# Stage seams: first loads moved, last rows stored slice by slice, mask kept

## The edit

- `front_stage`: the last gated rows are stored slice by slice, each after its own product, in place of four stores after the last one; the handover column `hp` is stored by ScalarE's queue and its transpose waits for one product less; the mask lies in a tensor kept for the next stage.
- `ssm_stage`: no load of the mask; block 1 of the rows is loaded by ScalarE's queue.
- `inner_stage`: rows first, then the identity; the input matrix in two halves with a semaphore each; TensorE waits for the halves, and for the small operands only at `x_proj`.
- `outer_stage`: the first block of `y` in four slices with a semaphore each; TensorE waits only for the constant that GpSimd sets. It also loads the identity, `wq`, `bq`, `bo` and the first three blocks of rows for `final_stage`, which no longer loads them.

```diff
@@ front_stage
+        msk = keep["msk"]
-            sp.wait_ge(h_te, 2)
-            sp.dma_start(hp_d[:, TAU:2 * TAU]..., ht[:]...).then_inc(out_d, 16)
-            store_xg(3)
+            for k in range(KD):
+                sp.wait_ge(prod, 1 + 7 * KD + k + 1)
+                sp.dma_start(xg_v[k, :, :, 3 * 64:4 * 64], xg[:, 1, k]).then_inc(stored, 16)
-            pe.wait_ge(prod, 1 + TILES)
+            pe.wait_ge(prod, 1 + TILES - 1)
             nc.tensor.transpose(pg[0:G, 0, 0:P], h[:], idn[:]).then_inc(h_tr, 1)
+            act.wait_ge(h_te, 2)
+            act.dma_start(hp_d[:, TAU:2 * TAU]..., ht[:]...).then_inc(out_d, 16)
@@ ssm_stage
-            sp.dma_start(msk[:], mask).then_inc(cst, 16)
             load(0)
-            load(1)
-            pool.wait_ge(cst, 17)
+            for g in range(GB):
+                act.dma_start(U[:, 1, g], xv[1, g]).then_inc(loaded[1], 16)
@@ inner_stage
+            sp.dma_start(x[:], xr[0]).then_inc(xin, 16)
             sp.dma_start(idn[:], ident).then_inc(idl, 16)
-            sp.dma_start(x[:], xr[0]).then_inc(xin, 16)
-            for t, v in ((win, ...), (cw, conv_w), (cb, conv_b), (xp, xp_t), (wd, dtw), (bd, dtb), (al, a_log), (isb, sel_b)):
+            for h in range(2):
+                cols = slice(h * DI // 2, (h + 1) * DI // 2)
+                sp.dma_start(win[:, :, cols], ...[:, :, cols]).then_inc(wnl[h], 16)
+            for t, v in ((cw, conv_w), (cb, conv_b), (al, a_log), (xp, xp_t), (wd, dtw), (bd, dtb), (isb, sel_b)):
+                if n == 0 and c % (CB // 2) == 0:
+                    pe.wait_ge(wnl[c // (CB // 2)], 17)
-                    if n == 0:
-                        pe.wait_ge(cst, 1 + 8 * 16)
+                if m == 0:
+                    pe.wait_ge(cst, 1 + 7 * 16)
@@ outer_stage
             def store(m):
+                if m:
+                    sp.wait_ge(q["st"], 1 + m * 16)
+                if 1 <= m <= 3:
+                    sp.dma_start(hand["x"][:, m - 1], xo[m - 1]).then_inc(q["fxl"], 16)
+                if m == 4:
+                    sp.dma_start(hand["wq"][:], ...).then_inc(q["fcl"], 16)
+                    for t, w in ((hand["idn"], ident), (hand["bq"], bq), (hand["bo"], bo)):
+                        sp.dma_start(t[:], w).then_inc(q["fcl"], 16)
-                load_y(0, 0, 0)
+                for k in range(CB // 2):
+                    sp.dma_start(y[:, 0, k:CB:CB // 2], yv[:, k:CB:CB // 2, 0:TB]).then_inc(q[f"yq{k}"], 16)
                 for k in range(CB // 2):
+                    if n == 0:
+                        pool.wait_ge(q[f"yq{k}"], 17)
                     nc.gpsimd.tensor_tensor(yh[:, k], y[:, v, k], y[:, v, k + CB // 2], ALU.add)...
-            pe.wait_ge(q["cst"], 1 + 16 * 5)
+            pe.wait_ge(q["mset"], 2)
@@ final_stage
-            sp.dma_start(idn[:], ident).then_inc(ldi, 16)
-            load_x(0)
-            sp.dma_start(wqs[:], w(wq)).then_inc(ldq, 16)
-            sp.dma_start(bqs[:], bq).then_inc(ldb, 16)
-            sp.dma_start(bor[:], bo).then_inc(ldc, 16)
-            load_x(1)
             sp.dma_start(rhs[:], w(rhs_t)).then_inc(ldr, 16)
             sp.dma_start(wos[:], w(wo_)).then_inc(ldo, 16)
-            load_x(2)
-            pe.wait_ge(ldi, 17)
-                pe.wait_ge(ldq, 17)
```

More of the change, by code:

```diff
@@ L94, in front_stage @@
         s = Scope(nc, ctx, "gp")
-        msk, idn = s.sb("msk", [P, P]), s.sb("idn", [P, P])
+        msk, idn = keep["msk"], s.sb("idn", [P, P])
         e0s = s.sb("e0s", [P, 1])
@@ L242, in _ @@
             sp.dma_start(hp_d.rearrange("(k p) t -> p k t", p=P)[:, :, 0:TAU], zero[:]).then_inc(out_d, 16)
-            sp.wait_ge(h_te, 2)
-            sp.dma_start(hp_d[:, TAU:2 * TAU].rearrange("(g c) t -> g c t", c=CH), ht[:].rearrange("g (c t) -> g c t", t=TAU)).then_inc(out_d, 16)
-            store_xg(3)
+            for k in range(KD):
+                sp.wait_ge(prod, 1 + 7 * KD + k + 1)
+                sp.dma_start(xg_v[k, :, :, 3 * 64:4 * 64], xg[:, 1, k]).then_inc(stored, 16)
             sp.wait_ge(out_d, 33)
@@ L440, in _ @@
             nc.scalar.copy(ht[:], pg[0:G, 0, 0:P]).then_inc(h_te, 1)
+            act.wait_ge(h_te, 2)
+            act.dma_start(hp_d[:, TAU:2 * TAU].rearrange("(g c) t -> g c t", c=CH), ht[:].rearrange("g (c t) -> g c t", t=TAU)).then_inc(out_d, 16)
             for q in range(3):
@@ L516, in _, with ssm_stage @@
             product(TILES - 1)
-def ssm_stage(nc, xgp, keep, hp_d, mask, ygp):
+def ssm_stage(nc, xgp, keep, hp_d, ygp):
     HB = G // GB
@@ L527, in ssm_stage @@
         s = Scope(nc, ctx, "ssm")
-        msk = s.sb("msk", [P, P])
+        msk = keep["msk"]
         U = s.sb("U", [P, NV, GB, CW])
@@ L540, in ssm_stage @@
         psb = s.ps("psb", [P, 2, GB, CW])
-        cst, toep = s.sem("cst"), s.sem("toep")
+        toep = s.sem("toep")
         loaded = [s.sem(f"loaded{v}") for v in range(NV)]
@@ L1678, in inner_stage @@
         ust = [s.sem("ust0"), s.sem("ust1")]
+        wnl = [s.sem("wnl0"), s.sem("wnl1")]
         nok, ak, bq, br, bv, bl, bt, bd1, bm, vt = [s.sem(n) for n in ("nok", "ak", "bq", "br", "bv", "bl", "bt", "bd1", "bm", "vt")]
@@ L1701, in _ @@
         def _(sp):
+            sp.dma_start(x[:], xr[0]).then_inc(xin, 16)
             sp.dma_start(idn[:], ident).then_inc(idl, 16)
-            sp.dma_start(x[:], xr[0]).then_inc(xin, 16)
-            for t, v in ((win, win_t.rearrange("(k p) e -> p k e", p=P)[:, :, 0:DI]), (cw, conv_w), (cb, conv_b), (xp, xp_t), (wd, dtw),
-                         (bd, dtb), (al, a_log), (isb, sel_b)):
+            for h in range(2):
+                cols = slice(h * DI // 2, (h + 1) * DI // 2)
+                sp.dma_start(win[:, :, cols], win_t.rearrange("(k p) e -> p k e", p=P)[:, :, cols]).then_inc(wnl[h], 16)
+            for t, v in ((cw, conv_w), (cb, conv_b), (al, a_log), (xp, xp_t), (wd, dtw), (bd, dtb), (isb, sel_b)):
                 sp.dma_start(t[:], v).then_inc(cst, 16)
@@ L1945, in _ @@
         def _(dve):
-            dve.wait_ge(cst, 1 + 8 * 16)
+            dve.wait_ge(cst, 1 + 7 * 16)
             nc.vector.tensor_scalar(al[:], al[:], 5.0, None, ALU.min).then_inc(nok, 1)
@@ L2530, in _, with outer_stage @@
                                     nc.vector.tensor_tensor(Z[:, zed(n) % RZ], a, Cm[:, ci(n)], ALU.mult).then_inc(cd, 1)
-def outer_stage(nc, ln_g, ln_b, skip, wout_t, y_d, u_d, z_d, x3_d, x4_d):
+def outer_stage(nc, ln_g, ln_b, skip, wout_t, y_d, u_d, z_d, x3_d, x4_d, hand, ident, wq, bq, bo):
     with ExitStack() as ctx:
@@ L2549, in outer_stage @@
         names = ("cst", "yin0", "yin1", "uin", "zin", "xin0", "xin1", "mm", "ctr", "sqd", "vm", "sd", "rs", "nr", "gb", "du", "gz", "om", "ook",
-                 "st", "seen", "zs", "win", "ys", "qs")
+                 "st", "seen", "zs", "win", "ys", "qs", "mset", "yq0", "yq1", "yq2", "yq3", "fcl", "fxl")
         q = {n: s.sem(n) for n in names}
@@ L2587, in store @@
             def store(m):
+                if m:
[3 more added lines that the diff above has]
+                if m == 4:
+                    sp.dma_start(hand["wq"][:], wq.rearrange("(k p) e -> p k e", p=P)).then_inc(q["fcl"], 16)
+                    for t, w in ((hand["idn"], ident), (hand["bq"], bq), (hand["bo"], bo)):
+                        sp.dma_start(t[:], w).then_inc(q["fcl"], 16)
                 sp.wait_ge(q["ook"], 1 + m * NU + NU)
@@ L2618, in _ @@
             blocks(front, pair, back)
+            sp.wait_ge(q["fxl"], 1 + 3 * 16)
+            sp.wait_ge(q["fcl"], 1 + 4 * 16)
             sp.wait_ge(q["st"], 1 + (NB - 1 + NU) * 16)
@@ L2622, in _ @@
         def _(pool):
-            nc.gpsimd.memset(mean[:], 1.0 / DI).then_inc(q["cst"], 16)
-            nc.gpsimd.memset(eps[:], EPS).then_inc(q["cst"], 16)
+            nc.gpsimd.memset(mean[:], 1.0 / DI).then_inc(q["mset"], 1)
+            nc.gpsimd.memset(eps[:], EPS).then_inc(q["mset"], 1)
             def gate(n, v):
@@ L2632, in half_sums @@
             def half_sums(n, v):
-                pool.wait_ge(q[f"yin{v}"], 1 + (n - v) * 8 + 16)
+                if n:
+                    pool.wait_ge(q[f"yin{v}"], 1 + (n + v) * 8)
                 pool.wait_ge(q["mm"], 1 + n)
                 for k in range(CB // 2):
+                    if n == 0:
+                        pool.wait_ge(q[f"yq{k}"], 17)
                     nc.gpsimd.tensor_tensor(yh[:, k], y[:, v, k], y[:, v, k + CB // 2], ALU.add).then_inc(q["ys"], 1)
@@ L2702, in _ @@
         def _(act):
-            act.wait_ge(q["cst"], 1 + 16 * 5)
+            act.wait_ge(q["mset"], 3)
+            act.wait_ge(q["cst"], 1 + 16 * 3)
             def squares(n, v):
@@ L2813, with final_stage @@
 HB4 = P // HD
-def final_stage(nc, x4_d, ident, wq, bq, wo_, bo, rhs_t, keep, out_d):
+def final_stage(nc, x4_d, hand, wo_, rhs_t, keep, out_d):
     SC = 1.0 / float(np.sqrt(np.float32(HD)))
@@ L2823, in final_stage @@
         s = Scope(nc, ctx, "fi")
-        idn = s.sb("idn", [P, P])
```

(22 more changed lines are left out.)

## The computation

```python
# 1 gated linear recurrence, per channel d with a 16x16 matrix A[d]
xg = x * sigmoid(x @ Wg.T + bg)
s_t = s_{t-1} @ A[d] + xg_t * Bp[d];  y_t = s_t . Cp[d] + Dp[d] * xg_t
x = LN(x + LN(y + xg) * gamma + beta)
# 2 cross attention on ctx_1024 (77 rows), 3 FFN with quantised weights and activations
x = LN(x + xattn0(x, ctx));  x = LN(x + ffn_qdq(x))
# 4 selective scan: d_inner 1024, d_state 16
x_in, z = split(x @ in_proj_w.T);  x_in = silu(causal_conv4(x_in))
dt, B, C = from(x_in @ x_proj_w.T)
h_t = clip(h_{t-1} * exp(dt*A) + clip(dt*B_t*x_in_t));  y_t = h_t . C_t
y = LN(y) * ln_g + ln_b + D * x_in
x = LN(x + (y * silu(z)) @ out_proj_w.T)
# 5 cross attention with 16 heads, 6 int8-rounded product
x = LN(x + xattn1(x, ctx));  x = LN(x + int8_matmul(x, rhs))
```

## The kernel as it stood

| | before |
|---|---|
| median of 3 runs, us | 4922.24 (4918.29 to 4922.49) |
| profiled execution, us | 4921.85 |
| its span, us | 4920.1 |
| granted TensorE clock, mean | 0.938 |
| TensorE busy | 4214.1 us (86%) |
| VectorE busy | 3491.7 us (71%) |
| ScalarE busy | 2223.4 us (45%) |
| GpSimd busy | 2661.4 us (54%) |
| DMA, mean over the span | 128 GB/s |

### Profiler output for the unedited kernel

The page is one execution under the profiler, slowest core; times in us unless marked ns, Lnnn a source line. Parts: engine busy times, 40 slices in busy tenths (PEclk is TensorE's granted clock), DMA queues, the critical chain, the costliest instruction groups (busy, mean ns, idle before and its releaser), DMA issues. The chain is left out here.

```text
span 4920.1 us, 49550 instructions
## 1 busy us (share of the span) xinstructions
PE 4214.1 (86%) x16120; PEld 2396.0 (49%) x16120; DVE 3491.7 (71%) x3891; ACT 2223.4 (45%) x3966; POOL 2661.4 (54%) x1559
## 2 busy tenths in 40 slices
PE   8998987799999369979938888888898888978887
PEld 6776875444444124433314555555555543435554
DVE  5554338522377555559878999999999997955677
ACT  1211114322254721037755766666766664523343
POOL 4544966000033011028868999999999986622221
PEclk9999996699999679989969999999999998999999
DMA  3332225222377765435552151151251216630110
GB/s 108 101 94 70 82 83 188 86 103 103 114 285 289 312 230 205 154 110 185 198 209 76 67 177 64 65 174 63 68 171 65 69 41 262 234 122 9 35 35 35
DMA packets 365218, 632.02 MB, mean 128 GB/s; under 512 B 67382, under 2 KB 152919, under 8 KB 352930
## 3 DMA queue, kind: packets, MB, share of 16 engines
q1 hardware_dynamic: 327906, 585.84, 34.0%
q10 hardware_dynamic: 37056, 43.00, 2.4%
HBM read 400.60 MB, written 228.15 MB: 128 GB/s over the span
## 5 line engine op out<-in xcount | busy, mean ns | idle before, releaser
L2308 POOL TENSOR_TENSOR sc_X<-sc_Bm,sc_w 128x1024 f32<-128x1024 f32 x512 | 1192.9, 2368 | 102.7 <-DVE sc_A L2484 39.8
L2432 PE MATMUL sc_yp<-sc_Z,sc_idn 128*128 128x512 f32 x1408 | 674.5, 602 | 22.6 <-DVE sc_Z L2489 20.8
L1375 PE MATMUL ff_ps<-ffn_R,hand_w 128*128 128x512 f32 x1536 | 662.9, 594 | 0.7 <-ACT ffn_R L1414 0.7
L2330 ACT ACTIVATE sc_A<-sc_dt,keep_A 128x1024 f32<-128x1024 f32 x512 | 575.0, 1123 | 164.6 <-DVE sc_Z L2489 83.9
L1375 PEld LDWEIGHTS ff_ps<-ffn_R,hand_w 128*128 128x128 f32 x1536 | 292.1, 191 | 366.0 <-issue 364.0
L2360 ACT ACTIVATE sc_hT<-sc_tp,sc_ct 128x128 f32<-128x128 f32 x1280 | 362.7, 366 | 175.1 <-PE sc_tp L2412 174.0
L2432 PEld LDWEIGHTS sc_yp<-sc_Z,sc_idn 128*128 128x128 f32 x1408 | 249.4, 192 | 274.5 <-issue 211.7
L2419 PEld LDWEIGHTS sc_yp<-sc_idn,sc_hT 128*128 128x128 f32 x2560 | 306.6, 192 | 112.7 <-ACT sc_hT L2360 80.4
L2419 PE MATMUL sc_yp<-sc_idn,sc_hT 128*128 128x128 f32 x2560 | 318.2, 278 | 15.1 <-ACT sc_hT L2360 15.1
L2489 DVE TENSOR_TENSOR sc_Z<-sc_A,sc_Cm 128x1024 f32<-128x1024 f32 x256 | 313.5, 1225 | 8.8
L2484 DVE TENSOR_TENSOR_SCAN sc_A<-sc_A,sc_X 128x1024 f32<-128x1024 f32 x128 | 292.2, 2282 | 30.9 <-ACT sc_A L2330 26.7
(11 more groups left out here) (423 smaller groups left out, 8095.2 us busy)
## 6 DMA issues: line engine op xcount, KB each, us to landing
sc_Bm<-d_xd SPq DMA_DIRECT2D x64, 512.0 KB, 7.8
ffn_gate_d<-ff_o SPq DMA_DIRECT2D x96, 256.0 KB, 2.3
ffn_up_d<-ff_o SPq DMA_DIRECT2D x96, 256.0 KB, 6.4
ffn_g_d<-ff_z SPq DMA_DIRECT2D x24, 1024.0 KB, 6.7
ffn_R<-ffn_up_d SPq DMA_DIRECT2D x22, 1024.0 KB, 13.3
sc_Cm<-d_xd SPq DMA_DIRECT2D x44, 512.0 KB, 8.3
ffn_R<-ffn_g_d SPq DMA_DIRECT2D x19, 1024.0 KB, 10.4
hand_x<-d_x SPq DMA_DIRECT2D x16, 1024.0 KB, 7.2
```

The costliest lines, as they stand in the source:

```text
L1375: last = nc.tensor.matmul(ps[:, 2 + t % 6], w[:, k, h * P:(h + 1) * P], xt[:, n, k], start=(k == 0), stop=(k == KD - 1))
L2308: nc.gpsimd.tensor_tensor(X[:, k % RX], Bm[:, n], w[:, j % 2], ALU.mult).then_inc(db, 1)
L2330: nc.scalar.activation(A[:, k % 2], dt[:, j % 2], ACT.Exp, scale=keepA[:, n:n + 1]).then_inc(ex, 1)
L2432: last = nc.tensor.matmul(yp[:, e * TB:(e + 1) * TB], idn[:], Z[:, zed(n) % RZ, e * TB:(e + 1) * TB], start=(n == FIRST), stop=(n == NS - 1))
```

## Measured

About level: a run takes 0.42% less time than it did.

| | before | after |
|---|---|---|
| median, us (7 runs each) | 4922.24 | 4901.79 |
| ratio | | 0.9958, 95% interval 0.9948 to 0.9968 |
| profiled execution, us | 4921.85 | 4899.63 |
| its span, us | 4920.1 | 4897.8 |
| granted TensorE clock, mean | 0.938 | 0.941 |

What follows compares the result with a forecast made beforehand. Stages run one after another with barriers, so only waits at stage edges were counted: terms at five seams sum to about 18.5 us, 4922 - 18.5 = 4903.7 us. Expected 4904 us, 8 times in 10 between 4896 and 4913.

Steps and rivals of the forecast that it cites:

- End of the gating stage: Gating stage's end: three slices stored as their products end, the last taking about a quarter of 7.31 us; 5 to 7 us.
- Mask: Recurrence: the mask's transfer disappears from the head of the queue; 0.4 to 1 us gained.
- Input projection: Its head: TensorE needs only the first half of the matrix, 2 us; rows asked for first, 0.4 us.
- Output stage: First block of y in four slices: GpSimd's sums run beside the arrival; 3.5 us gained.
- Last stage: Its start: rows, identity and weights already lie in place; 6 us gained, nearly all on the path.
- The strongest way to the other side: Output stage: 4 MB brought forward hold up z, 11 us back; under 10 us gain left, near 4924 us; within 0.2%: 0.16.

## Afterwards

### Why the prediction was right, and which of its terms were not

The prediction said 4904 us (4896 to 4913), faster; 4901.8 us was measured. Its mechanism was that each stage's first engine work waits for loads, and the gating stage's end for stores, with nothing else to do in the meantime, so that what is taken off these waits comes off the time. That is the main cause of the 20.5 us. Between the two traces the stretches at the seams shortened by 8.84 us at the end of the gating stage, 3.08 in the first block of the recurrence, 3.18 up to the first result of the input projection, 0.97 up to the output stage's gating and 6.11 up to the last stage's first work: 22.2 us, as much as the two profiled executions differ by. The runs agree: the changed kernel with one part undone lost 7.4 us when the last rows were stored together again (4910.2), 2.2 when the mask was loaded again (4905.0), 5.1 when the input projection waited for its loads again (4907.5), 1.7 when the first block of y came in one piece (4904.1) and 6.0 when the last stage loaded for itself (4908.8). Each of these differences is uncertain by about 5 us, so the two smallest could not be told from nothing by time; their sum, 22.4 us, is the whole gain within that spread. That the forecast sum came so close is partly luck: the output stage brought 2.5 us less than forecast, and the gating stage, the mask and the input projection brought about 2.8, 1.1 and 0.8 us more.

- End of the gating stage, forecast 5 to 7 us: right cause, too small. From the end of the last product to the next stage's first transfer it took 15.47 us before and 6.63 after, 8.84 us less; with the stores alone put back it took 13.98. The forecast counted 5.5 us, three quarters of the 7.31 us of issue. But the last slice's issue took 0.51 us and not a quarter of 7.31, which is 1.3 us more; and that issue began 0.03 us after the last product, where the rows had begun 1.33 us after it behind the handover column in the same queue, a gain that the forecast named and put at nothing. The remaining 0.7 us lie between the last issue and the next stage's first transfer (6.83 us before, 6.09 after); their cause is open.
- Mask, forecast 0.4 to 1 us: mis-sized. The step that failed is that only the place in the queue was counted. GpSimd's expansions run one behind the other from the stage's first moment and pace the first block, so the whole delay of their start counted. GpSimd began 1.80 us after the stage's first transfer before, 0.03 after, and 2.29 with the mask loaded again; the product that waited for it came at 27.62, 25.83 and 28.13 us, and the whole recurrence took 239.19, 236.68 and 238.64 us. So the mask is worth 1.8 us; the other 1.3 us of the first block's 3.08 came behind that product, where the same 49 products took 10.57 us at a granted clock of 0.68 before and 9.28 at 0.82 after. Block 0's rows arrived later than before (first product 4.79 us after the stage's start before, 5.66 after), and that cost nothing: the product that waits for GpSimd came at the same 25.83 to 25.86 us with first products between 5.66 and 6.36 us. Block 1, now asked for on ScalarE's queue at the same moment (477.28 and 477.29 us), is a likely reason, but sixteen small loads behind block 0 were brought forward too, and no run separates the two. The Trainium skill (Trainium Kernel Development and Optimization, section Key Constraints) says that transfers issued from the different engines' queues share the same DMA engines and interleave, so that a second queue saves only issue time; this trace agrees as to the sharing: up to the first product the SyncE queue had moved 0.58 MB and the ScalarE queue 0.52 MB.
- Input projection, forecast 2.4 us: mis-sized by little. To the first eviction of a product (ScalarE's copy of it out of the accumulator) the stage took 19.52 us before and 16.34 after, 3.18 us less. With the old head put back alone it took 19.35 us, and the whole stage 421.13 us, against 417.57 (421.59 before): none of it was lost later. The eight loads that TensorE had waited for were not all small, as the forecast had it: one was the 2 MB matrix.
- Output stage, where the first block of y comes in four slices so that GpSimd sums one while the next arrives, forecast 3.5 us: this term failed. The sums did run beside the arrival, and the reciprocal behind them came 5.26 us sooner; but the step that the rest of the stage would follow was wrong. GpSimd's sums of the second block, still waiting for their load until 4067.23 us, now fell on VectorE's eight multiplies, which took 9.20 us and not 4.90, and the gating work began only 0.97 us sooner. With the second block asked for earlier, the two no longer met, the multiplies took 4.91 us at an unchanged DMA share of 1.05, and the stage fell from 318.94 to 314.95 us. The Trainium skill (SBUF — State Buffer, section Who interferes with whom) says that a VectorE instruction with two inputs in SBUF contends with a GpSimd instruction that reads SBUF; this trace agrees, with 9.20 against 4.91 us for the multiplies and 6.64 against 4.95 for the sums.
- Last stage, forecast 6 us: right. TensorE's first work came 6.15 us after the stage's start before and 0.04 after; with the stage loading for itself again it was 6.26, and the kernel 6.0 us slower. The whole last stage took 542.3 us before, 537.0 after and 544.8 with its own loads again.
- The strongest way to the other side, that 4 MB brought forward would hold up the output stage's own loads and give 11 us back: it did not happen. That stage took 318.32 us without them and 318.94 to 319.57 with them, about 1 us more, although the DMA engines were full in places (share 1.04 at 389 GB/s in the changed kernel). The reason given, that blocks are loaded one ahead, fits a full stretch being followed by an emptier one (0.53 in a window 16 us later), but no run tests it.

### What to carry to other kernels

At a barrier between stages, the time from the last producer's end to the first consumer's start is worth measuring as one stretch, since everything that follows one behind the other in it is on the path: here the stores, the next stage's first loads and the first work that needs them. Ask which engine the first block is paced by: a small operand that holds up that engine costs its whole delay (1.8 us here for the mask), and a block that is late for another engine can cost nothing. And an earlier start moves work onto other work: before counting such a gain to the end of a stage, look at which engine pair will now run at the same time.

### What the runs showed of the hardware that was not expected

- VectorE's multiplies of two SBUF tensors (128x512) ran at about 0.61 us each alone (4.91 us for eight) and 1.15 us each (9.20 us for eight) with GpSimd's additions beside them, and the additions at 1.24 us alone (4.95 for four) and 1.66 us then. Full DMA engines alone (share 1.05) left the multiplies at 4.91 us.
- TensorE's clock moves the first work of a stage by as much as some of these terms. The same 49 products near the end of the recurrence's first block took 7.92 us at a granted clock of 1.00 in the run with the second block of y asked for earlier, where TensorE had waited 0.48 us for GpSimd just before; 9.27 to 9.29 us at 0.82 in three traces, after waits of 1.52 to 2.53 us; and 10.57 and 10.69 us at 0.68 in two, after waits of 2.52 and 1.98 us. In the kernel before, TensorE ran at the lower of its two levels (1.2 GHz; granted clock 0.52) behind that wait; in the run with the last rows stored together it waited for nothing there and stayed at the upper level (2.4 GHz). The windows of these two traces, 27.6 and 28.0 us after the stage's first transfer (granted clock, DMA share and GB/s are the last three columns), the kernel before first:

```profile
512.74:516.74 4.00, 4.00 (x19) 4.00 (x20) 0.78 (x2) 0.00 (x0) 4.00 (x4) 0.52 0.00 0
```

```profile
512.40:516.40 4.00, 3.98 (x27) 3.62 (x27) 2.98 (x5) 0.00 (x0) 4.00 (x5) 1.00 0.00 0
```

  TensorE is busy throughout in both, with 19 products in one and 27 in the other.
- The first query products of the last stage took 14.00 us in the profile of the kernel before and 15.78 to 16.38 in the seven other traces, with the loads as before or brought forward. Why the one was faster stays open; a comparison of the two profiles alone would have charged 1.8 us to the change.
